# Inverse square roots of the second dense pass: a GpSimd power operation in place of a bit trick and three Newton rounds on VectorE

## What was changed

The variances are written by one instruction of seven columns for each norm, without a wait between them. GpSimd waits for them and raises them to the power -0.5 in one operation, `take_powers`, whose call stands behind the addition (`p2_add`) of the next group in its program. VectorE waits for that operation and then takes the products that the normalisation needs. The shift, the subtraction from the seed and the nine Newton instructions are gone.

```diff
+            def take_powers(c, a, b):
+                cols = slice(a * G, b * G)
+                wait(pool, var_ready, var_ready.done(c))
+                pool.tensor_tensor(RS[:, cols], RV[:, cols], HALF[:, cols], ALU.pow).then_inc(powers.sem, 1)
...
             p2_add(0, 0)
             p2_add(1, 1)
+            take_powers(0, 1, 2)
...                                        # first loop
                     p2_add(q + 2, u)
+                    take_powers(q + 1, 0, 3)
...                                        # second loop
                     p2_add(r + 2, u)
+                    take_powers(r + 1, 1, 3)
                     p2_add(r + 3, 1 - u)
+                    take_powers(r + 2, 0, 3)
                     wait(pool, d3["u"], d3["u"].done(q))
                     pool.tensor_tensor(XM[:, :, 0:D], XM[:, :, 0:D], scratch(8), ALU.add).then_inc(d3["u2"].sem, 1)
                     p2_add(r + 4, u)
+                    take_powers(r + 3, 1, 4)
...
+            dve.memset(HALF[:, :], -0.5)
...                                        # inverse_roots, on VectorE
-                then(ts(v, mv[:, cols, 1], LN_EPS, None, ALU.add))
                 if b > 2:
-                    then(ts(RV[:, use[2]], SS1, 1.0 / D, LN_EPS, ALU.mult, ALU.add))
-                then(ts(bits, v.bitcast(i32), 1, None, ALU.logical_shift_right))
-                then(ts(bits, bits, -1.0, SEED, ALU.mult, ALU.add))
-                for _ in range(NEWTON):
-                    then(tt(t, y, y, ALU.mult))
-                    then(stt(out=t, in0=t, scalar=-0.5, in1=v, op0=ALU.mult, op1=ALU.mult))
-                    then(stt(out=y, in0=t, scalar=1.5, in1=y, op0=ALU.add, op1=ALU.mult))
+                    ts(RV[:, use[2]], SS1, 1.0 / D, LN_EPS, ALU.mult, ALU.add)
+                for m in [m for m in range(a, b) if m != 2]:
+                    last = ts(RV[:, use[m]], mv[:, use[m], 1], LN_EPS, None, ALU.add)
+                last.then_inc(var_ready.sem, 1)
+                wait(dve, powers, powers.done(c))
```

More of the change, by code:

```diff
@@ L53 @@
 LN_EPS, BN_EPS = 1e-5, 1e-4
-SEED = float(0x5F3759DF)
-NEWTON = 3
 ROUND = float(3 << 22)
@@ L173, in build @@
         SS1, SD1, R1, SS2, SD2, R2, RM, SS3, SD3, R3, NDD, EM, CS, RW = (small[:, n, :] for n in range(14))
-        RV, RS, RT, NB = (sb(name, [P, 4 * G]) for name in ("RV", "RS", "RT", "NB"))
+        RV, RS, HALF, NB = (sb(name, [P, 4 * G]) for name in ("RV", "RS", "HALF", "NB"))
         ST = sb("ST", [P, 4, G, 6])
@@ L276, in build @@
             p2[k] = Step(p1[k].sem, p1[k].lead, NG + 1)
-        CHAIN = 7 + 3 * NEWTON
+        CHAIN = 3
         inv = Chain(sem("inverse_roots"), CHAIN)
+        var_ready, powers = step("variances_ready"), step("powers_taken")
         p2_x, p2_st = [sem("p2_x0"), sem("p2_x1")], [sem("p2_stored0"), sem("p2_stored1")]
@@ L1550, in inverse_roots @@
                 mv = MV[:, :, :, :].rearrange("p n k c -> p (n k) c")
-                v, y, t = RV[:, cols], RS[:, cols], RT[:, cols]
-                bits = y.bitcast(i32)
+                v = RV[:, cols]
                 n = [0]
```

## The program it belongs to

```python
x = _layernorm(x + _L0_gnn_ref(x, src, dst, ...))
x = _layernorm(x + _L1_gnn_ref(x, src, dst, ...))
x = _layernorm(x + _L2_gnn_ref(x, edge_index, edge_attr_128, ...))   # its own batch norm over all rows
x = _layernorm(x + _L3_gnn_ref(x, edge_index, edge_weight, ...))
# _layernorm(x) = (x - mean(x)) / sqrt(var(x) + 1e-5), over the 128 features of a row
```

## Where the time went without the edit

| what | value |
|---|---|
| measured time, median of 2 | 2527.61 us (2525.07 to 2530.15) |
| span of the profiled execution | 2536.3 us |
| VectorE busy | 1700.9 us, 67% |
| GpSimd busy | 1036.7 us, 41% |
| VectorE busy, 1850 to 2000 us of the span | 132.27 of 150 us |
| VectorE busy, 2150 to 2300 us of the span | 135.50 of 150 us |
| GpSimd busy, 2150 to 2300 us of the span | 49.16 of 150 us |
| one chain of roots of 14 columns: first instruction (L1566) to the instruction behind the chain (L1730) | 2014.39 to 2017.74 us |

### Its profile

One profiled execution on the slowest core, in us unless ns is written; L12 is line 12 of the kernel. 1 busy time (PEld: TensorE's weight loads), 2 busy tenths in 40 slices (PEclk: granted clock), 3 DMA queues, 4 the chain that ended last, 5 costly groups with the idle time before them and its releaser, 6 DMA issues. The chain is left out here.

```text
span 2536.3 us, 36147 instructions
## 1 busy us (share of the span) xinstructions
PE 1347.1 (53%) x7442; PEld 1120.5 (44%) x7442; DVE 1700.9 (67%) x6790; ACT 1232.7 (49%) x4066; POOL 1036.7 (41%) x942
## 2 busy tenths in 40 slices
PE   5766667746655886655567744445333433333200
PEld 2435557646654775544456634444232322323200
DVE  5647765547755896767723369998688988988700
ACT  1325455546653664554522235555466666666500
POOL 5747700044424554655355422332323233333376
PEclk9976777767777998566678856666655565656555
DMA  2124433356645562443379812222323233323211
GB/s 76 48 59 135 135 100 93 104 98 118 117 108 110 122 139 69 124 131 109 102 142 148 135 43 69 69 65 73 104 81 109 87 102 95 102 84 98 75 40 41
DMA packets 232195, 244.50 MB, mean 96 GB/s; under 512 B 20264, under 2 KB 189626, under 8 KB 232110
## 3 DMA queue, kind: packets, MB, share of 16 engines
q1 hardware_dynamic: 210030, 205.85, 26.1%
q0 software_dynamic: 22080, 37.82, 12.6%
HBM read 145.88 MB, written 98.98 MB: 97 GB/s over the span
## 5 line engine op out<-in xcount | busy, mean ns | idle before, releaser
L599 POOL TENSOR_TENSOR WK<-WK 128x896 f32<-128x896 f32 x58 | 121.5, 2096 | 563.7 <-ACT WK L1200 563.7
L528 POOL DMA_INDIRECT GS<-sums,IX x294 | 284.2, 967 | 117.6 <-issue 85.8
L718 PE MATMUL pY<-WK 128*128 128x128 f32 x784 | 151.7, 371 | 246.3 <-DVE WK L1585 137.5
L646 PE MATMUL acc<-bias,ones 3*128 3x512 bf16 x116 | 53.4, 561 | 390.4 <-DVE WK L1717 389.1
L718 PEld LDWEIGHTS pY<-WK 128*128 128x128 f32 x784 | 141.4, 278 | 254.2 <-issue 254.2
L528 POOL DMA_INDIRECT GS<-in_x,IX x196 | 193.1, 985 | 75.8 <-issue 52.4
L1216 ACT ACTIVATE GS<-WK,NB,RS 128x128 f32<-128x128 f32 x392 | 156.6, 481 | 91.4 <-DVE NB L1562 71.3
L904 PEld LDWEIGHTS acc<-w2s,WK 128*128 128x128 f32 x812 | 177.5, 330 | 42.3 <-issue 42.3
L904 PE MATMUL acc<-w2s,WK 128*128 128x128 f32 x812 | 194.2, 432 | 0.0
L646 PEld LDWEIGHTS acc<-bias,ones 3*128 3x128 bf16 x116 | 7.3, 105 | 407.8 <-issue 393.5
L1209 ACT ACTIVATE GS<-WK,NB 128x128 f32<-128x128 f32 x392 | 151.3, 388 | 42.0 <-DVE WK L1730 42.0
(11 more groups left out here) (309 smaller groups left out, 4347.0 us busy)
## 6 DMA issues: line engine op xcount, KB each, us to landing
WK<-x_dram SPq DMA_DIRECT2D x60, 448.0 KB, 3.3
WK<-in_xT SPq DMA_DIRECT2D x58, 448.0 KB, 5.3
x_dram<-WK SPq DMA_DIRECT2D x56, 448.0 KB, 5.1
out<-GS SPq DMA_DIRECT2D x56, 448.0 KB, 3.0
sums<-PT SPq DMA_DIRECT2D x42, 448.0 KB, 3.3
WK<-sums SPq DMA_DIRECT2D x42, 448.0 KB, 6.2
WK<-xd_dram SPq DMA_DIRECT2D x28, 448.0 KB, 3.9
sums<-PT SPq DMA_DIRECT2D x14, 462.0 KB, 4.0
```

Source lines behind the costliest of these rows:

```text
L528: pool.indirect_dma_start(GS[:, u, k, 0:width], None, rows_of, bass.IndirectOffsetOnAxis(ap=IX[:, u, k:k + 1], axis=0)).then_inc(gathered[ ...
L599: pool.tensor_tensor(scratch(3), scratch(3), scratch(u), ALU.add).then_inc(p2["t"].sem, 1)
L646: mm(to[:, a * D:b * D].rearrange("p (k f) -> p k f", f=D), ones3[0:3, :], bias3[0:3, :].unsqueeze(1).broadcast_to([3, b - a, D]), start=T ...
L718: last = mm(pYt[:, k, :], scratch(M)[:, k, :], scratch(EQF)[:, k, :], start=True, stop=True)
```

## Measured

Slower: a run takes 7.6% more time than it did.

The kernel after takes 2720.72 us (2720.57 to 2720.86), against 2527.61 us before: a ratio of 1.0756, 95% interval 1.0715 to 1.0797. It is 193 us slower.

The account below looks back on a forecast made before the run. The prediction took VectorE, together with GpSimd, to bound the second pass, and the change to close a ring through the late power. Over both loops 71 + 56X, with X about 0.8 us, made 116 us more: 2640 us, between 2580 and 2710.

Parts of the forecast that it names:

- VectorE, together with GpSimd, bounds the pass before: Second pass: VectorE stands still when meeting GpSimd additions; removing eleven dependent instructions per chain saves 130 us of VectorE in all.
- The power stands behind the addition of the next group: GpSimd's program: variances ready at about 2014.8, addition ends at 2020.5; addition, power, update and L1717 form one ring.
- X: GpSimd power with its handshakes, in each of 56 groups: estimated at about 0.8 us, priced by no row.
- 56X: The power's part of the added time over 14 steps of both loops, in 71 + 56X, with X about 0.8 us.
- With X at zero the ring costs 71 us: Both loops, 14 steps each: the ring adds 71 us besides the power's own 56X.
- this sum: Step times: first loop 22.7 + X against 20.4 us, second 45.4 + 3X against 42.6; together 71 + 56X.
- The strongest way to the other side: Second pass: unseen slack in the ring and small X return nearly half of 130 us, about 2465 us; faster by over 2%: 0.06.

## Review

### Why the forecast had the direction right and the size wrong

The main cause of the 193 us: the root became a GpSimd power of 3.7 us (21 columns) or 2.6 us (14 columns) in the one ring that now sets the pace of the second dense pass: L1717 (the VectorE addition that frees TensorE for the next group), the product on TensorE, Relu and Exp on ScalarE, the GpSimd addition, the power, the update (the VectorE instructions that normalise the group), L1717 of the next group. With a multiplication of 0.2 us in the same place and all waits kept, the kernel takes 2537.4 us; the power takes it to 2720.7 us, so its length costs 183 us. The late place, behind the addition of the next group, costs another 105 us (with the multiplication) to 136 us (with the power), measured by putting the operation before the next addition instead. The work taken off VectorE gives back about 97 us: the multiplication at the early place, in front of that addition, against before. Walked from kernel to kernel that is -97 + 105 + 183 = 191 us; the steps share their end points, so they must add up, and that is no check of its own. Nor are place and length independent: the place costs 31 us more with the power than with the multiplication.

Point by point:

- *VectorE, together with GpSimd, bounds the pass before, so the removed instructions are worth time.* Right for VectorE; what GpSimd's additions cost it there was not measured by itself. Leaving out the nine Newton instructions alone took the kernel before from 2534.5 to 2439.0 us. The forecast spoke of 130 us for eleven instructions; the worth measured is 95 us for nine, whose durations come to 108 us; L1717 then waits for the addition 16 times, 65 us in all, instead of twice, 21 us.
- *The power stands behind the addition of the next group, and the overlap of the update with that addition goes.* Right: with the power shrunk to a multiplication, the late place alone takes back all that the removed work was worth, and the kernel is 7 us over the one before. The lost overlap was smaller than it looks, though: before, the update stood beside the addition for 3.74 us, where it takes 1.93 us alone. In the kernel after, the variances are ready at 2065.8 us, the power starts at 2071.7 and VectorE waits 8.5 us.
- *The power with its handshakes (X) takes about 0.8 us, for each of 56 groups.* Wrong, and this is the step that put the time outside the range. It was an estimate between two rows that said nothing of it: the small GpSimd operations of 0.1 to 0.5 us are copies, fills, index patterns and masks, and an addition of 896 columns in 2.07 us is 0.0023 us a column. The power takes 0.155 us a column, 67 times as much. Only seven columns of power per chain, the others multiplied, brought the kernel from 2720.7 to 2633.0 us. The term 56X was put at 45 us; the power's own rows make it 192 us.
- *With X at zero the ring costs 71 us.* Wrong the other way, by about 80 us. With the multiplication (X about 0.26 us, from its start to that of the VectorE instruction behind it) this sum says +86 us, and that kernel is 7 us over the one before. Three parts of it show in the traces. First, the edge sum of the second loop was charged with 4.1 us: an update of 2 us and an addition of 2.1 us. That addition takes 3.70 us in the kernel before too, not 2.1, but it lies beside the group's update, which keeps its 1.92 us, and so outside the ring; the groups with it take 14.8 us where the sum had 16.8. Second, one step of 42.6 us was taken for the mean of the second loop, which is 43.4 us. Third, the first loop was worked out as 23.0 us a step and takes 20.34 us; part of that is TensorE's clock. The sum took the product of seven tiles at its duration of before, 3.35 us. With the multiplication it takes 1.83 us in eight of the fourteen steps, with a granted clock of 1.00, the 2.4 GHz level, where that was read; steps with the short product are 19.8 to 20.3 us long, those with the long one 21.8 to 22.7 us, the first step of the loop apart (15.6 us). The last 0.3 to 1.2 us of a step to 23.0 stay unexplained. In the kernel after the same sum, with the power's own 3.70 us, says 26.4 us a step; the steps with the long product take 25.2 to 26.4 us, those with the short one 23.4 to 23.7 us, the first apart (19.1 us). Why the clock rises in some steps and not in others was not tested.
- *Two errors of opposite sign.* That the forecast missed by 81 us and not by 147 is luck. The power was too short by 147 us in all and the rest too long by about 80 us, so 2640 us came out where 2721 was measured. Had the power been priced rightly and the rest left as it was, the sum would have said about 2790 us, which is 70 us too long.
- *The strongest way to the other side: the ring has slack, and VectorE stays the bound.* It didn't happen in this kernel, because the late place and the length use the slack up. It is what a multiplication in front of the next addition shows: 2432.8 us, 4% faster than before. But with a real power in that place the kernel is still 2% slower than before (2585.0 us), and its trace shows the addition starting only behind the 3.7 us of the power on the same engine.

Left open: the edge sum on GpSimd takes 3.69 to 3.70 us in every trace, where most additions of the same size take 2.07 us. Either its layout is slow, or it waits for the update on VectorE that starts just before it. It ends 2.0 us behind that update (1990.75 against 1988.80 us with the late multiplication), about the length of an undisturbed addition, which speaks for the wait; no run parts the two.

### What to carry to other kernels

Before a chain is handed to another engine, find where in that engine's program the hand-over will stand, and what it waits for in front of it: here the place alone made VectorE wait 5.9 us in a plain group, and exchanging the two calls, wherever they stand in the two loops, took back 136 of the 193 us. An operation that no row prices has to be measured at its real width before anything else is summed; an addition on the same engine says nothing of a power. And a dependent chain of tiny instructions on the pacing engine has real worth (95 us for 504 of them here), but only until a ring of waits through the other engines becomes the longer one.

### What the hardware showed that was not expected

In the kernel after, a GpSimd power in f32 took 1.53, 2.60 and 3.70 us for 7, 14 and 21 columns on 128 partitions: 0.155 us a column, against 0.0023 us a column for an addition of 896 and 0.208 to 0.233 us for a whole multiplication of 7 to 21. The Trainium skill, "GPSIMD Engine Reference", section "3.1 Elementwise — side-by-side cycle accounting", gives about 2.6 cycles an element for a two-input addition, which at its 1.2 GHz is an estimate of 1.94 us for 896 columns; the 2.07 us of these traces agree.
